# A Mamba-2 layer with a gated feed-forward on one core: input order, gate tiles, output-weight splits and job places changed

## The chip, the core and the metric

The kernel runs on one core of a Trainium2 chip. The metric is the device time in microseconds of one execution; the median of several runs counts. Inputs and outputs lie in device memory, all of it in float32.

## What is computed

For a batch of 2 rows with 512 tokens of 512 channels:

```
proj = x @ in_proj_w.T                      # gate 8192, xBC 10240, dt 128
xBC  = silu(causal_conv4(xBC) + conv_b)     # x 8192, B 8x128, C 8x128
dt   = clip(softplus(dt + dt_bias))
y    = selective scan in chunks of 128 tokens, 128 heads of 64, 8 groups
       (decays exp(cs_l - cs_s), state carried from chunk to chunk) + x * D
out  = rms_norm_by_group(y * silu(gate)) * norm_w @ out_proj_w.T
x1   = layernorm(x + out)
x2   = layernorm(x1 + down(silu(gate(x1)) * up(x1)))     # 1376 hidden channels
```

## The kernel before, in words

The work is cut into 16 units, one for each of 2 batch rows and 8 groups (`u`), and each unit into 4 steps, one for each chunk of 128 tokens (`n = 4u + q`). Every engine has its own hand-written instruction stream, and the streams are tied by semaphores. No planner is at work: `jobs_of(n)` (line 237) lists by hand which tiles of the *next* unit's input projection run in each step, in five places `j[0]` to `j[4]`, and every engine walks through the same list.

A tile is a job: `("c", u, t)` is one of 10 convolution tiles of a unit (8 of x, one of B, one of C), `("g", u, t)` one of 8 gate tiles, `("f", i, x)` a tile of the feed-forward (gate or up), `("x", c)` a transposition of the first layer norm's result. The list `before` (line 235) holds the tiles that run ahead of step 0: 8 gates and 10 convolution tiles of unit 0. Results go to three PSUM banks in turn (`ring`), in the order of the list `order`.

A projection is made of split numbers: ScalarE rounds a weight piece to the matmul's type (`split_hi`, line 610), GpSimd subtracts that from the raw piece (`split_lo`, line 503, the subtraction is line 509), and TensorE runs 12 matmuls for three of the four products (line 1093). SyncE loads pieces five jobs ahead, the splits run three jobs ahead. A convolution tile is emptied by ScalarE with the first tap (line 626), by VectorE with three more taps (line 784) and by ScalarE with the silu (line 634); a gate tile by ScalarE alone (line 639).

A step on TensorE: the tiles of `j[0]`, the B and C products (lines 1202, 1203), for q > 0 the state's output product (line 1208), the tiles of `j[1]` and `j[2]`, for q < 3 the new state (line 1222), the sum of squares (line 1148) and output projection of the step before (lines 1136, 1139, 1142, three passes of 8), the other tiles (ahead of the projection where `late(n)` holds), the transposes of x for the next step (line 1159), and the diagonal product (line 1244), which waits for VectorE's masked scores (line 872).
A step on VectorE: x times dt (line 825), the end of y of the step before (835, 842), taps of `j[0]`, the masked product (848) and B's copy (851), for q > 0 the output product times its decay (885, 888), taps of `j[1]`, squares (879), exponents (864), taps of `j[2]`, the state (895, 897), exponents, in a step with q = 1 the second parts of the output weights (`scale_wo`, line 920), the mean square (904), the scores (872), the accumulation (914) and the taps of `j[3]` and `j[4]`.
GpSimd has products with per-head numbers (523, 531, 538), the rest of y's split (545), the weight splits and the power for the root mean square (553). ScalarE has the decays: a rectifier (694) and exponentials (700).

Output weights, once a unit, in the step with q = 1: for 8 tiles ScalarE writes `hi = round(raw * norm_w)` (line 705), and VectorE writes `raw * norm_w - hi` (line 920). TensorE's third pass (line 1142) waits for these tile by tile.

Prologue: SyncE loads the hidden states in two halves of the channels (all 1024 tokens), the dt weights between them, and the first weight piece (lines 386 to 389). TensorE computes dt for all 1024 tokens (line 1167), then runs `before`. ScalarE and VectorE round the first batch row (lines 710, 941).

Turn between the batch rows: in step 27 (`CPB * (G - 1) - 1`) SyncE loads the second row when the last convolution tile of unit 7 is done (lines 468 to 473), and ScalarE and VectorE round it at their step's end (lines 757 to 762 and 1018 to 1023).

Of the kernel before, what the change touches and what calls it, by code (L numbers as in the profile page):

```python
# [7 lines left out]
F32 = mybir.dt.float32  # L8
# [37 lines left out]
def build(nc, hid_t, hid_rows, w_pieces, w_dt, conv_wb, chan, dt_bias, w_out, ffn_gate, ffn_up, ffn_down,  # L46
          neg_heads, identity, tri, last_row, out, cs_rows, ecs_rows, stat_rows, sums):
    with ExitStack() as ctx:
# [79 lines left out]
        w_dt_in = sem("w_dt_in")  # L128
        hid_in = [sem("hid_in0"), sem("hid_in1")]
        hid_hi = sem("hid_hi")  # L130
        hid_lo = sem("hid_lo")
# [7 lines left out]
        wo_hi = sem("wo_hi")  # L139
        wo_lo = sem("wo_lo")  # L140
        gst_in = [sem("gst_in0"), sem("gst_in1")]
        csg_in = sem("csg_in")
# [92 lines left out]
        before = [("g", 0, t) for t in range(XT)] + [("c", 0, t) for t in range(CT)]  # L235

        def jobs_of(n):


            u, q = divmod(n, CPB)  # L240
            if u + 1 < U:
                c = [[0, 1, 2], [3], [4, 5, 6], [7, 8, 9]][q]
                g = [[0, 1], [2, 3, 4], [5, 6], [7]][q]
                if q == 1:
                    kinds = [("c", c[0]), ("g", g[0]), ("g", g[1]), ("g", g[2])]
                elif q == CPB - 1:
                    kinds = [("c", c[0]), ("g", g[0]), ("c", c[1]), ("c", c[2])]
                else:
                    kinds = [("c", c[0]), ("g", g[0]), ("c", c[1]), ("g", g[1]), ("c", c[2])]
                parts = [[(k, u + 1, t)] for k, t in kinds]  # L250
                return parts + [[]] * (5 - len(parts))
            f = [[("f", i, x) for x in range(2)] for i in range(FT)]
            return {0: [[], [], [], [("x", c) for c in range(CPB)], f[0]],
                    1: [f[1], f[2], [], f[3], []],
                    2: [f[4], f[5], [], f[6], []],
                    3: [f[7], [], [], f[8], []]}[q]

        def late(n):


            return n % CPB == 1 or n == CPB * (G - 1) - 1

# [41 lines left out]
        def _(sp):  # L304
# [49 lines left out]
            def load_chan(u):  # L354
                if u >= 2:
                    sp.wait_ge(xd_done, CPB * (u - 1))
                    sp.wait_ge(wo_lo, XT * (u - 1))
                sp.dma_start(chp[:, u % 2, :, :], chan[u % G]).then_inc(chan_in[u % 2], 16)
# [26 lines left out]

            sp.dma_start(hid_raw[:, 0:2, :], hid_t[:, 0:2, :]).then_inc(hid_in[0], 16)
            sp.dma_start(w_dt_raw, w_dt).then_inc(w_dt_in, 16)
            sp.dma_start(hid_raw[:, 2:4, :], hid_t[:, 2:4, :]).then_inc(hid_in[1], 16)
            load_piece(0)
            sp.dma_start(bias_row, dt_bias.broadcast_to((P, NH))).then_inc(par_in, 16)  # L390
            sp.dma_start(neg_row, neg_heads.broadcast_to((P, NH))).then_inc(par_in, 16)
# [45 lines left out]
            for n in range(NS):  # L437
                u, q = divmod(n, CPB)
                j = jobs_of(n)
                if n + 1 < NS:  # L440
                    load_e(n + 1)
                if n == CPB * (U - 1):
                    sp.wait_ge(y_done, CPB * (U - 1))
                    for c in range(CPB):
                        sp.dma_start(rows[c], sums[:, c, :]).then_inc(rows_in, 16)
                for job in j[0]:
                    load_after(job)
                if q == 0:
                    if u + 2 < U:
                        load_cpar(u + 2)  # L450
                    if u + 1 < U:
                        load_gst(u + 1)
                        load_csg(u + 1)
                for job in j[1]:
                    load_after(job)
                if (n + 1) % CPB and n + 1 < NS:
                    load_ecs(n + 1)
                for job in j[2]:
                    load_after(job)
                if q == 1 and u + 1 < U:  # L460
                    load_chan(u + 1)
                if q == 0 and u:
                    load_wo(u)
                if CPB * (G - 1) < n <= CPB * G:
                    store_acc(n - 1 - CPB * (G - 1))
                for job in j[3]:
                    load_after(job)
                if n == CPB * (G - 1) - 1:

                    sp.wait_ge(conv_mm, cno(G - 1, CT - 1))  # L470
                    for h in range(2):
                        sp.dma_start(hid_room[:, 1, 2 * h:2 * h + 2, :], hid_t[:, 2 * h:2 * h + 2, S:2 * S]
                                     ).then_inc(hid_in[h], 16)
                if CPB * (G - 1) + 1 < n <= CPB * G + 1:
                    reload_acc(n - 2 - CPB * (G - 1))
                for job in j[4]:
                    load_after(job)
# [19 lines left out]
        def _(pool):  # L497
# [43 lines left out]
            def y_rest(n):  # L541
                pool.wait_ge(y_hi, n + 1)
                if n:
                    pool.wait_ge(out_mm, n)
                pool.tensor_tensor(yhl[:, 1, :, :], y[:, :, :], yhl[:, 0, :, :].bitcast(F32), ALU.subtract  # L545
                                   ).then_inc(y_lo, 1)

            def rs(n):
                k = n % 2
# [19 lines left out]
            for n in range(NS):  # L569
# [11 lines left out]
                for job in j[1] + j[2]:  # L581
                    split_after(job)
                if n:
                    rs(n - 1)
# [24 lines left out]
        def _(act):  # L609
# [92 lines left out]
            def scale_wo(u, a, b):  # L702
                for t in range(a, b):
                    act.wait_ge(wo_in[t // 2], 16 * (u + 1))
                    act.activation(wo[:, 0, t, :], wo_raw[:, t, :], ACT.Identity, scale=chp[:, u % 2, 1, t:t + 1]
                                   ).then_inc(wo_hi, 1)

            for h in range(2):
# [25 lines left out]
            for n in range(NS):  # L734
# [21 lines left out]
                evacuate(j[4])  # L756
                if n == CPB * (G - 1) - 1:
                    flush()
# [13 lines left out]
        def _(dve):  # L772
# [143 lines left out]

            def scale_wo(u, a, b):
                for t in range(a, b):
                    dve.wait_ge(wo_hi, u * XT + t + 1)
# [64 lines left out]
            for n in range(NS):  # L984
# [21 lines left out]
                if q == 1:  # L1006
                    scale_wo(u, 0, XT)
                if n:
# [8 lines left out]
                evacuate(j[4])  # L1017
                if n == CPB * (G - 1) - 1:
                    for h in range(2):
# [40 lines left out]
        def _(pe):  # L1060
# [68 lines left out]
            def project_out(n):  # L1129
# [10 lines left out]
                for t in range(XT):  # L1140
                    pe.wait_ge(wo_lo, XT * u + t + 1)
                    mm = pe.matmul(bank(job)[:, :], yhl[:, 0, t, :], wo[:, 1, t, :], start=False,  # L1142
# [21 lines left out]
            pe.wait_ge(w_dt_in, 16)  # L1164
            for c in range(NCH):
                for k in range(KT):
                    mm = pe.matmul(pA[:, c * P:(c + 1) * P], hid_raw[:, k, c * P:(c + 1) * P], w_dt_raw[:, k, :],
# [24 lines left out]
            for n in range(NS):  # L1192
# [4 lines left out]

                run(j[0])
                if q == 0:
                    pe.wait_ge(conv_out, cno(u, CT - 1))  # L1200
# [3 lines left out]
                if q:  # L1204
# [6 lines left out]
                    mm.then_inc(yoff_mm, 1)  # L1211
                run(j[1])
                run(j[2])
                if q < CPB - 1:
# [16 lines left out]
                if not late(n):  # L1231
                    run(j[3])
                run(j[4])
                if n + 1 < NS:
                    x_by_token(n + 1)
# [76 lines left out]
```

## Time and profile before

| what | us |
|---|---|
| median of 3 runs | 1818.03 (1816.43 to 1820.84) |
| the profiled execution: its own time | 1820.69 |
| its span, first to last instruction | 1818.9 |
| TensorE (PE) busy | 1764.2 (97%) |
| VectorE (DVE) busy | 1345.5 (74%) |
| ScalarE (ACT) busy | 1120.5 (62%) |
| GpSimd (POOL) busy | 888.7 (49%) |

PE is TensorE's matmuls, PEld its weight loads, SPq SyncE's queue, which issues the DMAs. In a row of the timeline stand: start in us from the span's start, duration in us, engine, line, operation, output <- inputs, shapes, the number of instructions merged into the row, and in brackets how long the engine had been idle before it and what ended that. A row of the waits view reads: who waited, for whom, us in total, how often, the longest. Over the span the DMA engines move 127 GB/s of device memory traffic.

### The profile page before, as it was taken

What the parts mean: (1) busy time and instruction counts of PE and PEld (TensorE: products, weight loads), DVE (VectorE), ACT (ScalarE), POOL (GpSimd) and SP (SyncE); (2) the same over time, 40 slices, a digit from 0 to 9 for tenths busy, and PEclk for the clock granted to TensorE, in tenths of its full rate; (3) what the DMA queues carried; (4) which work ended last, traced back from release to release, by engine and by line L of the source; (5) the groups of instructions that cost most, each with busy time, mean ns of one, the idle gap of its engine ahead of it and who ended that gap; (6) DMA issues with size and microseconds to landing.
All of it is one profiled execution on the core that took longest, in us unless ns stands there. A gap on an engine that the chain in (4) does not pass through costs nothing. (4 is left out here: it accounts for less than half of the span.)

```text
span 1818.9 us, 25809 instructions
## 1 busy us (share of the span) xinstructions
PE 1764.2 (97%) x9648; PEld 1415.5 (78%) x9648; DVE 1345.5 (74%) x1624; ACT 1120.5 (62%) x1466; POOL 888.7 (49%) x643
## 2 busy tenths in 40 slices
PE   7889999999999999899999999999999999999998
PEld 6678888888878888778888887888888887786583
DVE  4678887888888988789887888888888888563112
ACT  4776757676766667576757576776667676551120
POOL 3345555554554656345555454555645454453140
PEclk9999999999999999999999999999999999899999
DMA  4733535353434435344735343434434343533130
GB/s 142 246 101 105 172 105 172 103 157 111 155 103 144 132 114 168 105 143 128 207 105 170 101 160 101 156 112 130 146 114 160 109 158 94 162 87 100 29 91 23
DMA packets 166524, 232.93 MB, mean 128 GB/s; under 512 B 26272, under 2 KB 98592, under 8 KB 166144
## 3 DMA queue, kind: packets, MB, share of 16 engines
q1 hardware_dynamic: 166400, 231.28, 41.5%
q8 instruction: 78, 1.28, 0.3%
q14 instruction: 46, 0.38, 0.1%
HBM read 224.94 MB, written 6.29 MB: 127 GB/s over the span
## 5 line engine op out<-in xcount | busy, mean ns | idle before, releaser
L1093 PE MATMUL ring<-hid,w 128*128 128x512 f32 (+1 forms) x3984 | 969.6, 398 | 12.1 <-DVE hid L1021 4.6
L1093 PEld LDWEIGHTS ring<-hid,w 128*128 128x128 f32 (+1 forms) x3984 | 742.5, 189 | 186.1 <-issue 27.1
L509 POOL TENSOR_TENSOR w<-w_room,w 128x512 fp32r<-128x512 f32 (+1 forms) x332 | 424.5, 1285 | 481.6 <-ACT w L616 480.4
L784 DVE SCALAR_TENSOR_TENSOR cacc<-ring,cpar,cacc 128x511 f32<-128x511 f32 (+2 forms) x480 | 358.9, 748 | 229.0 <-ACT cacc L626 215.4
L626 ACT ACTIVATE cacc<-ring,cpar 128x512 f32<-128x512 f32 x160 | 123.8, 774 | 228.2 <-PE ring L1093 221.3
L616 ACT ACTIVATE w<-w_room 128x512 fp32r<-128x512 f32 (+1 forms) x332 | 203.7, 620 | 13.1 <-DMA w_room<-ffn_up 6.5
L694 ACT ACTIVATE E<-E 128x1024 f32<-128x1024 f32 x128 | 135.2, 1056 | 102.5 <-DVE E L864 102.4
L634 ACT ACTIVATE xc<-cacc 128x512 f32<-128x512 f32 x160 | 101.0, 631 | 112.1 <-DVE cacc L784 110.2
L864 DVE TENSOR_TENSOR E<-E,pM 128x1024 f32<-128x1024 f32 x128 | 155.1, 1212 | 1.7
L545 POOL TENSOR_TENSOR yhl<-y,yhl 128x1024 fp32r<-128x1024 f32 x64 | 153.7, 2401 | 0.0
L872 DVE TENSOR_TENSOR E<-E,pM 128x1024 f32<-128x1024 f32 x128 | 149.8, 1211 | 0.0
L553 POOL TENSOR_TENSOR small<-small 128x1 f32<-128x1 f32 x64 | 35.2, 549 | 228.9 <-DVE small L904 228.9
L523 POOL TENSOR_TENSOR xD<-xc,chp 128x1024 f32<-128x1024 f32 x64 | 121.5, 1898 | 45.3 <-DVE pB L835 45.3
L531 POOL TENSOR_TENSOR xds<-xdt,gst 128x1024 f32<-128x1024 f32 x48 | 91.4, 1905 | 106.3 <-DVE xdt L825 106.3
L1244 PE MATMUL pB<-E,xdt 128*64 128x128 f32 x2048 | 125.9, 276 | 11.6 <-DVE E L872 11.6
L1136 PE MATMUL ring<-wo,yhl 128*128 128x512 f32 x512 | 134.2, 404 | 0.0
L700 ACT ACTIVATE E<-E 128x1024 f32<-128x1024 f32 x128 | 128.5, 1052 | 0.7
L1244 PEld LDWEIGHTS pB<-E,xdt 128*64 128x64 f32 x2048 | 110.5, 137 | 23.7 <-DVE E L872 15.4
L1142 PE MATMUL ring<-wo,yhl 128*128 128x512 f32 x512 | 126.6, 389 | 0.0
L1139 PE MATMUL ring<-wo,yhl 128*128 128x512 f32 x512 | 126.5, 389 | 0.0
L1139 PEld LDWEIGHTS ring<-wo,yhl 128*128 128x128 f32 x512 | 96.1, 188 | 20.0
L1142 PEld LDWEIGHTS ring<-wo,yhl 128*128 128x128 f32 x512 | 96.1, 188 | 20.0
(103 smaller groups left out, 2105.5 us busy)
## 6 DMA issues: line engine op xcount, KB each, us to landing
w_room<-w_pieces SPq DMA_DIRECT2D x288, 256.0 KB, 2.9
E<-cs_rows SPq DMA_DIRECT2D x128, 512.0 KB, 4.7
wo_room<-w_out SPq DMA_DIRECT2D x64, 512.0 KB, 5.4
ecsb<-ecs_rows SPq DMA_DIRECT2D x96, 256.0 KB, 4.3
w_room<-ffn_gate SPq DMA_DIRECT2D x20, 256.0 KB, 3.1
w_room<-ffn_up SPq DMA_DIRECT2D x20, 256.0 KB, 3.2
wo_room<-hid_t SPq DMA_DIRECT2D x2, 1024.0 KB, 6.2
acc<-hid_rows SPq DMA_DIRECT2D x8, 256.0 KB, 4.5
```

Source lines behind the costliest of these rows:

```text
L509: pool.tensor_tensor(w[:, k, 1, :, 0:r], w_room[:, k, 1, :, 0:r], w[:, k, 0, :, 0:r].bitcast(F32), ALU.subtract).then_inc(w_lo, 1)
L545: pool.tensor_tensor(yhl[:, 1, :, :], y[:, :, :], yhl[:, 0, :, :].bitcast(F32), ALU.subtract).then_inc(y_lo, 1)
L616: act.activation(w[:, k, 0, :, 0:r], w_room[:, k, 1, :, 0:r], ACT.Copy).then_inc(w_hi, 1)
L694: act.activation(ev, ev, ACT.Relu, scale=-1.0).then_inc(relu_done, 1)
L784: dve.scalar_tensor_tensor(out=o, in0=bank(job)[:, 0:S - d], scalar=cpar[:, u % 2, t, TAPS - 1 - d:TAPS - d], in1=o, op0=ALU.mult, op1=ALU ...
L864: dve.tensor_tensor(ev, ev, col.unsqueeze(2).broadcast_to((P, HALF, P)), ALU.subtract).then_inc(seg_done, 1)
L872: dve.tensor_tensor(ev, ev, cbm.unsqueeze(1).broadcast_to((P, HALF, P)), ALU.mult).then_inc(score_done, 1)
L1093: mm = pe.matmul(bank(job)[0:r, :], w[:, wslot(job), x, k, 0:r], hid[:, v, k, :], start=(i == 0), stop=(i == len(passes) - 1))
L1136: pe.matmul(bank(job)[:, :], yhl[:, 0, t, :], wo[:, 0, t, :], start=(t == 0), stop=False)
L1139: pe.matmul(bank(job)[:, :], yhl[:, 1, t, :], wo[:, 0, t, :], start=False, stop=False)
L1142: mm = pe.matmul(bank(job)[:, :], yhl[:, 0, t, :], wo[:, 1, t, :], start=False, stop=(t == XT - 1))
L1244: mm = pe.matmul(pB[k % 2 * HD:(k % 2 + 1) * HD, k // 2 * P:(k // 2 + 1) * P], xdt[:, k, :], E[:, n % 2, k, :], start=True, stop=True)
```

## The change

It does six things:

1. The hidden states of the first batch row are loaded first (two halves of the channels, 512 tokens), then the dt weights and the first piece, then the second row's tokens, with a semaphore of their own (`row_in`), for which TensorE waits before the second half of the dt product.
2. Two gate tiles of unit 1 are put among the first unit's convolution tiles (after the second and after the sixth of them); step 0 keeps three convolution tiles, of which TensorE runs two ahead of the B and C products.
3. Steps 25 to 27 have 5, 5 and 3 tiles instead of 4, 5 and 4; in step 27 TensorE runs all three tiles ahead of the B and C products, and SyncE's loading of the second row moves up accordingly. Step 27 is no longer `late`.
4. In the last step the tiles `f[8]` move from `j[3]` (behind the output projection) to `j[1]` (ahead of the sum of squares).
5. In step 60 the transposes for step 61 move ahead of the tiles in `j[4]`.
6. Of the eight output-weight tiles the last two are split in another way: ScalarE writes `raw * norm_w` over the raw tile, and GpSimd subtracts `hi` from it (`rest_of_wo`). VectorE does six tiles. TensorE waits for the two others by a semaphore of their own.

```diff
+        before.insert(XT + 2, ("g", 1, 0))
+        before.insert(XT + 7, ("g", 1, 1))
...
-                if q == 1:
+                if n == 0:
+                    kinds = [("c", t) for t in c]
+                elif n == CPB * (G - 2) + 1:
+                    kinds = [("c", c[0]), ("g", g[0]), ("g", g[1]), ("g", g[2]), ("g", g[2] + 1)]
+                elif n == CPB * (G - 2) + 2:
+                    kinds = [("c", c[0]), ("g", g[0] + 1), ("c", c[1]), ("g", g[1] + 1), ("c", c[2])]
+                elif n == CPB * (G - 2) + 3:
+                    kinds = [("c", t) for t in c]
+                elif q == 1:
...
-                    3: [f[7], [], [], f[8], []]}[q]
+                    3: [f[7], f[8], [], [], []]}[q]
+        WO_DVE = XT - 2
+        TURN = CPB * (G - 1) - 1
...
-            return n % CPB == 1 or n == CPB * (G - 1) - 1
+            return n % CPB == 1
...
-            sp.dma_start(hid_raw[:, 0:2, :], hid_t[:, 0:2, :]).then_inc(hid_in[0], 16)
+            for h in range(2):
+                sp.dma_start(hid_raw[:, 2 * h:2 * h + 2, 0:S], hid_t[:, 2 * h:2 * h + 2, 0:S]).then_inc(hid_in[h], 16)
             sp.dma_start(w_dt_raw, w_dt).then_inc(w_dt_in, 16)
-            sp.dma_start(hid_raw[:, 2:4, :], hid_t[:, 2:4, :]).then_inc(hid_in[1], 16)
             load_piece(0)
+            sp.dma_start(hid_raw[:, :, S:2 * S], hid_t[:, :, S:2 * S]).then_inc(row_in, 16)
...
+            def rest_of_wo(u):
+                for t in range(WO_DVE, XT):
+                    pool.wait_ge(wo_scaled, (XT - WO_DVE) * u + t - WO_DVE + 1)
+                    pool.tensor_tensor(wo[:, 1, t, :], wo_raw[:, t, :], wo[:, 0, t, :].bitcast(F32), ALU.subtract
+                                       ).then_inc(wo_rest, 1)
...
                 for job in j[1] + j[2]:
                     split_after(job)
+                if q == 1:
+                    rest_of_wo(u)
                 if n:
                     rs(n - 1)
...
+                    if t >= WO_DVE:
+                        act.wait_ge(wo_hi, XT * u + t + 1)
+                        act.activation(wo_raw[:, t, :], wo_raw[:, t, :], ACT.Identity,
+                                       scale=chp[:, u % 2, 1, t:t + 1]).then_inc(wo_scaled, 1)
...
-                for t in range(a, b):
+                for t in range(WO_DVE):
                     dve.wait_ge(wo_hi, u * XT + t + 1)
...
-                    pe.wait_ge(wo_lo, XT * u + t + 1)
+                    if t < WO_DVE:
+                        pe.wait_ge(wo_lo, WO_DVE * u + t + 1)
+                    else:
+                        pe.wait_ge(wo_rest, (XT - WO_DVE) * u + t - WO_DVE + 1)
...
             for c in range(NCH):
+                if c == CPB:
+                    pe.wait_ge(row_in, 16)
...
                 run(j[0])
+                if n in (0, TURN):
+                    run(j[1])
+                if n == TURN:
+                    run(j[2])
...
-                run(j[1])
-                run(j[2])
+                if n not in (0, TURN):
+                    run(j[1])
+                if n != TURN:
+                    run(j[2])
...
+                if n == CPB * (U - 1):
+                    x_by_token(n + 1)
                 run(j[4])
-                if n + 1 < NS:
+                if n + 1 < NS and n != CPB * (U - 1):
                     x_by_token(n + 1)
```

SyncE's second-row load (`hid_room`) stands behind `j[1]`'s loads in step 27 instead of `j[3]`'s; ScalarE and VectorE round that row at the end of step 27 as before. `load_chan` waits for the new semaphores in the new counts.

## Rows read from the trace of the kernel before

**Rows 1.** The page: busy time by engine, and the costliest group of instructions.
```profile
PE 1764.2 (97%) x9648; PEld 1415.5 (78%) x9648; DVE 1345.5 (74%) x1624; ACT 1120.5 (62%) x1466; POOL 888.7 (49%) x643
...
L1093 PE MATMUL ring<-hid,w 128*128 128x512 f32 (+1 forms) x3984 | 969.6, 398 | 12.1 <-DVE hid L1021 4.6
```
**Rows 2.** Waits of TensorE: us in total, times, longest.
```profile
PE pB L1244 <- DVE E L872: 11.6, 16, 0.8
PE pA L1167 <- DMA wo_room<-hid_t: 9.1, 1, 9.1
PE ring L1093 <- DVE hid L1021: 4.6, 1, 4.6
PE pB L1148 <- DVE red L879: 4.0, 2, 3.8
PE pA L1208 <- DVE xdt L825: 3.4, 1, 3.4
...
PE pM L1202 <- DVE E L864: 2.3, 1, 2.3
...
PE ring L1093 <- DVE hid L802: 1.4, 1, 1.4
```
**Rows 3.** Table of stretches: length, busy by engine (count), granted clock, DMA.
```profile
109.78:116.60 6.82, 6.14 (x23) 5.56 (x24) 6.43 (x9) 6.82 (x12) 6.12 (x4) 0.50 0.01 2
765.13:771.96 6.83, 5.12 (x12) 4.05 (x13) 5.16 (x5) 0.21 (x1) 3.76 (x2) 0.50 0.25 97
1642.36:1645.77 3.41, 3.34 (x9) 2.77 (x10) 2.44 (x4) 0.00 (x0) 0.55 (x1) 0.50 0.00 0
```
**Rows 4.** Timeline 690 to 713, step 25 (unit 6, q = 1).
```profile
696.51 2.56 ACT L705 ACTIVATE wo<-wo_room,chp 128x512 fp32r<-128x512 f32 x4
...
700.82 2.53 POOL L509 TENSOR_TENSOR w<-w_room,w 128x512 fp32r<-128x512 f32 x2
...
704.60 5.38 DVE L920 SCALAR_TENSOR_TENSOR wo<-wo_room,chp,wo 128x512 fp32r<-128x512 f32 x8
...
710.13 0.55 POOL L553 TENSOR_TENSOR small<-small 128x1 f32<-128x1 f32 x1 [6.78 <-DVE small L904]
...
712.36 0.88 PE L1244 MATMUL pB<-E,xdt 128*64 128x128 f32 x12 [0.74 <-DVE E L872]
```
**Rows 5.** Timeline 30 to 36, prologue: GpSimd and VectorE.
```profile
32.87 1.68 POOL L509 TENSOR_TENSOR w<-w_room,w 128x512 fp32r<-128x512 f32 x1 [1.81 <-ACT w L616]
33.43 2.20 DVE L961 SCALAR_TENSOR_TENSOR E<-y,E 128x1024 f32<-128x1024 f32 x1
```
**Rows 6.** Lines 936 and 784: duration in ns min/median/max, first and last start.
```profile
L936 DVE TENSOR_SCALAR acc<-acc,bag,ln_rstd x12: 545/546/1508, 818.5 to 1815.9; 128x512 f32<-128x512 f32 x12
...
L784 DVE SCALAR_TENSOR_TENSOR cacc<-ring,cpar,cacc x480: 739/748/753, 48.0 to 1542.5; 128x511 f32<-128x511 f32 x160
```
**Rows 7.** Timeline of ScalarE, 0 to 12: first rounding of the hidden states.
```profile
5.85 1.06 ACT L710 ACTIVATE hid<-wo_room 128x1024 fp32r<-128x1024 f32 x1 [3.84 <-DMA wo_room<-hid_t]
```
**Rows 8.** Timeline 80 to 107: step 0's exponents and scores, step 1's first tile.
```profile
82.63 2.35 DVE L864 TENSOR_TENSOR E<-E,pM 128x1024 f32<-128x1024 f32 x2
...
99.33 2.35 DVE L872 TENSOR_TENSOR E<-E,pM 128x1024 f32<-128x1024 f32 x2
...
103.63 3.06 PE L1093 MATMUL ring<-hid,w 128*128 128x512 f32 x12
```
**Rows 9.** Timeline 740 to 768: step 27 and the turn.
```profile
743.64 1.95 PE L1208 MATMUL pA<-xc,prev 128*128 128x128 f32 x16
...
749.17 1.21 DVE L879 TENSOR_REDUCE red<-pB 128x128 f32<-128x1024 f32 x1
...
757.77 2.01 ACT L700 ACTIVATE E<-E 128x1024 f32<-128x1024 f32 x2
...
763.36 1.99 ACT L761 ACTIVATE hid<-hid_room 128x1024 fp32r<-128x1024 f32 x2
...
766.85 1.65 PE L1093 MATMUL ring<-hid,w 128*128 128x512 f32 x3 [4.59 <-DVE hid L1021]
```

More of the change, by code:

```diff
@@ L129, in build @@
         hid_in = [sem("hid_in0"), sem("hid_in1")]
+        row_in = sem("row_in")
         hid_hi = sem("hid_hi")
@@ L140, in build @@
         wo_lo = sem("wo_lo")
+        wo_scaled = sem("wo_scaled")
+        wo_rest = sem("wo_rest")
         gst_in = [sem("gst_in0"), sem("gst_in1")]
@@ L356, in load_chan @@
                     sp.wait_ge(xd_done, CPB * (u - 1))
-                    sp.wait_ge(wo_lo, XT * (u - 1))
+                    sp.wait_ge(wo_lo, WO_DVE * (u - 1))
+                    sp.wait_ge(wo_scaled, (XT - WO_DVE) * (u - 1))
                 sp.dma_start(chp[:, u % 2, :, :], chan[u % G]).then_inc(chan_in[u % 2], 16)
@@ L457, in _ @@
                     load_ecs(n + 1)
+                if n == TURN:
+                    sp.wait_ge(conv_mm, cno(G - 1, CT - 1))
+                    for h in range(2):
+                        sp.dma_start(hid_room[:, 1, 2 * h:2 * h + 2, :], hid_t[:, 2 * h:2 * h + 2, S:2 * S]
+                                     ).then_inc(hid_in[h], 16)
                 for job in j[2]:
@@ L467, in _ @@
                     load_after(job)
[L468 to L473, printed above, removed]
                 if CPB * (G - 1) + 1 < n <= CPB * G + 1:
@@ L756, in _ @@
                 evacuate(j[4])
-                if n == CPB * (G - 1) - 1:
+                if n == TURN:
                     flush()
@@ L915, in add_out, with scale_wo @@
                                          in1=acc[:, q, :], op0=ALU.mult, op1=ALU.add).then_inc(acc_done, 1)
-            def scale_wo(u, a, b):
-                for t in range(a, b):
+            def scale_wo(u):
+                for t in range(WO_DVE):
                     dve.wait_ge(wo_hi, u * XT + t + 1)
@@ L1006, in _ @@
                 if q == 1:
-                    scale_wo(u, 0, XT)
+                    scale_wo(u)
                 if n:
@@ L1017, in _ @@
                 evacuate(j[4])
-                if n == CPB * (G - 1) - 1:
+                if n == TURN:
                     for h in range(2):
@@ L1198, in _ @@
                 run(j[0])
+                if n in (0, TURN):
+                    run(j[1])
+                if n == TURN:
+                    run(j[2])
                 if q == 0:
```

## The prediction

> **What bounds the kernel now.** I read the page first, then TensorE's waits, then the timeline around each wait. The page says that TensorE is busy for 1764.2 us of a span of 1818.9 [rows 1]. The change takes no matmul away, so all it can win is the 55 us in which TensorE is idle, and time at a lowered clock. The list of TensorE's waits [rows 2] says where the idle time lies: 9.1 us once at the start, 11.6 us in 16 short waits of at most 0.8 us for VectorE's masked scores (line 872), and five single waits of 1.4 to 4.6 us: 2.3 and 3.4 at the first two steps, 4.6 at the turn from the first batch row to the second, 1.4 and 3.8 in the last unit. The table of stretches adds a second price: after the waits of 3.4, 4.6 and 3.8 us the granted clock is 0.50, the lower of its two levels (1.2 of 2.4 GHz), for 3.41 to 6.83 us [rows 3]; a stretch costs half of what TensorE works in it: some 3.1, 2.6 and 1.7 us.
>
> A tile of the input projection is 12 matmuls, 969.6 us over 3984 of them, so 2.9 us, or 2.8 where tiles follow each other.
>
> **Start.** TensorE's first matmul waits 9.1 us for all 2.25 MB of the hidden states and the dt weights [rows 2]. The first 1 MB was in at 5.85, when ScalarE began on it [rows 7]; so 1.25 MB took 3.2 us, and a quarter MB some 0.65. After the change 1.25 MB are needed first: 6.5 us. The second row (1 MB behind a quarter MB of weights) is then due at some 9.7, and the first row's dt product covers its landing; without that cover the matmuls would wait for it and the gain would be nothing. I take 2.4 us, since the contiguous pieces get smaller (ends: 0 if they land no earlier, and 3.2). Everything up to the convolution follows in program order and moves along.
>
> **Tiles at the first convolution and step 0.** Two gate tiles go ahead (5.6 us), so the last convolution tile of the prologue, and VectorE's first exponents behind it, come 5.6 - 2.4 = 3.2 us later: they end at 82.63 + 2.35 + 3.2 = 88.2 [rows 8]. In step 0 two convolution tiles now run ahead of the B and C products, which covers the 2.3 us wait there. But VectorE's chain from the exponents to the end of step 0's scores took 16.7 us (84.98 to 101.68), and now has one more tile's taps in it (three of 748 ns [rows 6]), because the third tile has moved ahead of the state update. So step 0's diagonal product starts at 88.2 + 18.9 = 107.1 and ends some 109.0, against 103.63: 5.4 us later, with the same 23 tiles done in both kernels. TensorE has one tile, the state products and the transposes for that time and waits some 13 us in three pieces. On the other side, VectorE is no longer late at step 1: the wait of 3.4 and its 3.1 us of clock go, and a new stretch of half clock costs 1.7 to 3.4. Together with the start: 5.4 - 6.5 + 2.4 = **+1.3** (ends -3 and +5).
>
> **Two of eight output-weight tiles to GpSimd.** This happens once in each of 16 units. VectorE loses two of eight operations of line 920, which take 5.38 us together [rows 4]: 1.34 us less, right ahead of the scores for which TensorE waits 0.74 us. Taken alone, that would end the 15 waits of this kind (the sixteenth is step 0's). ScalarE gets two more operations: its four take 2.56 us, so its weight rounding for the next two tiles comes some 1.3 us later. GpSimd does these two splits next, and only then the two new subtractions, which wait for ScalarE. In the kernel before, its splits end at 703.35, and line 920 starts at 704.60; GpSimd then sits idle for 6.78 us until 710.13. So line 920 has never run beside GpSimd. With ScalarE 1.3 us later, GpSimd's splits end at 704.6, and its two subtractions (about 1.28 us each) lie right on line 920.
>
> What does that cost? Line 961 is the nearest row, the same VectorE operation with both tensors in SBUF. It was issued at 33.43 while a GpSimd subtraction ran to 34.55, and took 2.20 us, 1.08 of them after that end [rows 5]; GpSimd's own, issued while VectorE was at such an operation, took 1.68. Line 936 takes 546 ns in the median and 1508 once, at 818.5, beside a subtraction of line 509 [rows 6]. Line 784, which reads PSUM, takes 739 to 753 ns in all its 480 runs, with GpSimd busy or not. So an operation that reads SBUF alone stands still while GpSimd's runs. Each subtraction then costs line 920 about 1.28 less the 0.1 to 0.2 us that a blocked operation saves after its release: 2.2 us for both, against 1.34 saved. The scores come **0.9 us later** than now, and nothing behind them hides it: TensorE has a third pass that waits for the same tiles and 1 us of transposes left. Bounds: -0.74 (no blocking: the wait goes) and +1.24 (2 x 1.28 - 1.34); I take +0.9 because line 961 is nearest. The offsets of these rows repeat in 14 units (the last unit's differ and TensorE doesn't wait there; unit 0's is in the part above): 14 x 0.9 = **+12.6**. Behind the two subtractions GpSimd's queue holds the power for the root mean square (line 553), for which the accumulation behind the scores waits: it waits for VectorE itself now, 6.78 us, so that costs nothing. Behind ScalarE's two stand the outputs of a convolution and a gate tile, 1.3 us later; the ring has three banks and TensorE needs theirs two tiles on, so that is covered too; without the cover each unit would lose up to that 1.3 us.
>
> The Trainium skill, page "SBUF — State Buffer", section "Who interferes with whom", has a rule against this edit: a VectorE instruction with two SBUF inputs contends with a GpSimd instruction that reads SBUF, and the one issued second is blocked for the whole of the other. By that rule alone, with nothing saved after the release, a unit would lose 1.24 us and the 14 units 17. The rows of lines 961 and 936 agree with it; no run shows it on line 920 yet.
>
> **The turn (step 27).** Five tiles instead of four run in step 25, and step 27 keeps the three convolution tiles, all ahead of the state's output product (line 1208). So the second row's loading starts earlier, but it was not late: ScalarE rounds it at 763.36 because its exponentials ended at 759.78 and one tile followed [rows 9]. Now line 1208, and VectorE's work behind it, begins 2 tiles, 5.6 us, later. From its start: 1.8 us of products, two operations of 1.2, one tile's taps 2.2 and the sum of squares 1.2: 7.6 us, while TensorE has nothing to run before the square sum and waits for some 6. Then, as before, 9.4 us from the squares' end (750.38) to the exponentials' end (759.78), 2.0 us of rounding, and 1.5 us to the first tile: 20.5 us instead of 23.2. With the 5.6 the step has 26.1 us; its fourth tile (2.8) is run elsewhere. 26.1 + 2.8 - 23.2 = 5.7 us lost; the 2.6 us at half clock that follow the wait now are gained, since a lowered clock would fall into matmuls with a wait behind them. **+3** (ends 0 and +5.7). SyncE now waits for the last convolution tile ahead of the loads that follow tiles 2 and 3; weights are loaded five tiles ahead, 14 us, which covers that.
>
> **Last unit.** At step 60 eight transposes move into the wait of 1.4 us: **-1.0** (ends 0, -1.4). At step 63 two tiles move ahead of the square sum, into the wait of 3.8 us. VectorE's sums stand behind these tiles' product now, so 0.7 + 1.2 us remain as a wait of 2.0; 1.8 us and the 1.7 at half clock go: **-3.5** (ends -1.8, -5.5).
>
> **Sum.** 1.3 + 12.6 + 3 - 1 - 3.5 = +12.4. The profiled execution took 1820.69 us (span 1818.9), 2.7 over the median of 1818.03. Against its own time that gives 1833; against the median, 1830.
>
> **Rivals.**
> *VectorE keeps its port.* Line 920's operations overlap each other by 0.07 us (744 ns long, 0.67 apart). If GpSimd gets no turn among them, its second subtraction ends at about 711.1, TensorE's third pass waits for it instead, and the diagonal product starts where it does now. 14 x 0, and the rest sums to -0.2: **1818**. For it: no row has two such VectorE operations without a semaphore between them. Against: at 33.43 and in line 936 GpSimd's went first as soon as it was there.
> *No blocking, or GpSimd done in time (the other side).* In steps with q = 1: if line 920 runs on beside GpSimd, or the subtractions fall into the 1.25 us before 704.60, TensorE's 0.74 us go in 14 units. It decides at a delay of under 0.5 us for line 920 in all. -10.4 - 0.2: **1807**. For it: line 784 beside GpSimd. Against: rows 5.
> *The moved tiles win.* If VectorE's chain is shorter than I add up at steps 0 and 27, the waits of 2.3, 3.4 and 4.6 go with 5.7 us of clock: 16, and 2.4 of the start, against +12.6 - 4.5: some -10, **1808**. It decides where VectorE has the squares by the end of line 1208 in step 27. Against: its own operations in a row need 5.8 us after it.
>
> **Chances.** Slower as forecast 0.59, port kept 0.17, no blocking 0.14, moved tiles 0.10. That gives faster 0.24, same 0.17, slower 0.59 (0.3%, about what a measurement of this kernel can tell from no change, is 5.5 us). The forecast's own range is 1824 to 1841: 14 x 1.24 = 17.4 with +5 at the turn and +4 at the start, less 3 at the end. The whole range goes down to the faster cases: 1806 to 1841.
>
> **What would show it.** Right: line 920 at over 744 ns in one or two operations of each unit, with GpSimd's new line starting beside it; TensorE's wait ahead of line 1244 or in line 1142 over 0.74 us in 14 units; first matmul at 6.5 to 7; some 13 us of waits before 109; a wait of about 6 at the square sum of step 27. Wrong: line 920 at 744 throughout and no wait ahead of line 1244, or line 1208 of step 27 followed by no wait.

## The result and the profile after

The changed kernel takes 1831.63 us in the median of 6 runs (1829.60 to 1833.73), the kernel before 1818.83 in its 6 (1816.05 to 1820.84). The ratio is 1.0073, with a 95% interval of 1.0060 to 1.0086: **slower by 13 us**, as forecast (1830). The profiled execution took 1831.98 us, its span is 1830.2, 11.3 longer than before.

The page of the changed kernel, as [rows 1]:

```profile
PE 1774.6 (97%) x9648; PEld 1412.9 (77%) x9648; DVE 1356.9 (74%) x1592; ACT 1141.9 (62%) x1498; POOL 944.0 (52%) x675
...
L1177 PE MATMUL ring<-wo,yhl 128*128 128x512 f32 x512 | 137.3, 399 | 5.4 <-DVE wo L952 5.4
```

VectorE has 32 instructions fewer and is busy for 11 us *more*; what it still does has become longer. TensorE's waits say who pays, as [rows 2] (line 1289 is the old 1244, the diagonal product; 1183 the old 1148, the sum of squares; 1177 the old 1142, the third pass; 1204 the old 1167, dt; 1249 the old 1208, the state's output product; 1265 the old 1222, the new state; 1194 the old 1159, the transposes; 1125 the old 1093, the tiles; 952 the old 920, 904 the old 872, 911 the old 879, 929 the old 897, 1053 the old 1021):

```profile
PE pB L1289 <- DVE E L904: 8.3, 15, 1.4
PE pB L1183 <- DVE red L911: 8.1, 3, 6.0
PE pA L1204 <- DMA prev<-w_dt: 7.0, 1, 7.0
PE ring L1177 <- DVE wo L952: 5.4, 32, 0.4
PE pA L1265 <- issue: 4.3, 1, 4.3
...
PE pA L1194 <- DVE prev L929: 4.0, 1, 4.0
...
PE ring L1125 <- DVE hid L1053: 2.1, 1, 2.1
```

The third row is the start, 2 us shorter. The fourth is new: the third pass of the output projection now waits for the six tiles that VectorE kept (four times in unit 0, twice in each of units 1 to 14), while the wait for the scores (first row) has not gone: it is 0.49 us in most units where it was 0.74. Step 25, as [rows 4], shows why. First the timeline of GpSimd and VectorE, then the two lines alone in that step (duration in ns, minimum, median and maximum):

```profile
708.07 2.56 POOL L529 TENSOR_TENSOR w<-w_room,w 128x512 fp32r<-128x512 f32 x2 [1.32 <-ACT w L644]
...
710.48 6.15 DVE L952 SCALAR_TENSOR_TENSOR wo<-wo_room,chp,wo 128x512 fp32r<-128x512 f32 x6
...
710.58 3.52 POOL L571 TENSOR_TENSOR wo<-wo_room,wo 128x512 fp32r<-128x512 f32 x2
...
716.77 0.55 POOL L579 TENSOR_TENSOR small<-small 128x1 f32<-128x1 f32 x1 [2.68 <-DVE small L936]
```

```profile
L952 DVE SCALAR_TENSOR_TENSOR wo<-wo_room,chp,wo x6: 737/742/1789, 710.5 to 715.9; 128x512 fp32r<-128x512 f32 x6
...
L571 POOL TENSOR_TENSOR wo<-wo_room,wo x2: 1743/1774/1804, 710.6 to 712.3; 128x512 fp32r<-128x512 f32 x2
```

Six operations now take 6.15 us, where eight took 5.38 [rows 4]: GpSimd's splits (line 529) end just as line 952 starts, and its two subtractions (line 571) fall right onto it.

TensorE at the other places, from its timeline (step 0, the turn, the last step):

```profile
95.81 3.75 PE L1265 MATMUL pA<-xds,bT 128*128 128x512 f32 x4 [4.33 <-issue]
103.53 1.97 PE L1194 MATMUL pA<-ident,xc 128*128 128x128 f32 x8 [3.97 <-DVE prev L929]
106.92 3.68 PE L1289 MATMUL pB<-E,xdt 128*64 128x128 f32 x32 [1.42 <-DVE E L904]
...
757.90 1.95 PE L1249 MATMUL pA<-xc,prev 128*128 128x128 f32 x16
765.84 0.59 PE L1183 MATMUL pB<-small,red 128*128 128x1 f32 x2 [5.99 <-DVE red L911]
...
778.41 4.34 PE L1125 MATMUL ring<-hid,w 128*128 128x512 f32 x12 [2.09 <-DVE hid L1053]
...
1659.11 0.38 PE L1183 MATMUL pB<-small,red 128*128 128x1 f32 x2 [1.91 <-DVE red L911]
```

And three of the stretches at the lower clock, in the columns of [rows 3] (three more, of 3.41 us each, begin at 59.57, 779.78 and 1564.85):

```profile
93.70:110.77 17.07, 9.57 (x45) 6.25 (x46) 12.05 (x17) 12.42 (x17) 3.60 (x3) 0.50 0.38 78
762.72:769.54 6.82, 3.70 (x10) 3.02 (x11) 6.58 (x10) 2.23 (x4) 1.28 (x1) 0.50 0.02 8
1660.42:1663.84 3.42, 3.42 (x10) 2.64 (x9) 1.54 (x2) 0.00 (x0) 0.00 (x0) 0.50 0.00 0
```

**Where the time went**, read as the distance between the two traces at the same piece of work: +0.4 us when step 1's third pass starts (129.43 against 129.04); +2.1 at the diagonal product behind it (134.75 against 132.65); 16.8 at the diagonal product of unit 14 (1509.57 against 1492.80), of which the turn is 4.7 and units 1 to 14 are 10.0; 13.1 at the square sum of step 62 (1629.77 against 1616.67); 11.3 after the last step's and at the end.

### The profile page after: what moved, and what is told of

Read it like the earlier page. It is cut to its first block and busy times, and to the rows that moved or that the text cites. A ratio compares the mean times of both kernels' runs of the same rounds, so it can differ in the third digit from the quotient of the medians.

```text
span 1830.2 us, 25842 instructions
## 1 busy us (share of the span) xinstructions
PE 1774.6 (97%) x9648; PEld 1412.9 (77%) x9648; DVE 1356.9 (74%) x1592; ACT 1141.9 (62%) x1498; POOL 944.0 (52%) x675
## 3 DMA queue, kind: packets, MB, share of 16 engines
q8 instruction: 78, 1.28, 0.3%
## 5 line engine op out<-in xcount | busy, mean ns | idle before, releaser
L1177 PE MATMUL ring<-wo,yhl 128*128 128x512 f32 x512 | 137.3, 399 | 5.4 <-DVE wo L952 5.4
L1168 PE MATMUL ring<-wo,yhl 128*128 128x512 f32 x512 | 135.6, 407 | 0.0
L1171 PE MATMUL ring<-wo,yhl 128*128 128x512 f32 x512 | 127.4, 391 | 0.0
```

What stands on the lines that cost most here:

```text
L1168: pe.matmul(bank(job)[:, :], yhl[:, 0, t, :], wo[:, 0, t, :], start=(t == 0), stop=False)
L1171: pe.matmul(bank(job)[:, :], yhl[:, 1, t, :], wo[:, 0, t, :], start=False, stop=False)
```

## The experiments

All ratios are to the kernel before, timed on the same chip; 0.001 is 1.8 us. Each kernel has its own line numbers, so go by the tiles' names in the rows. The quoted expectations call experiment 7 e7, and so on. The theory: GpSimd's two subtractions stop VectorE's line 952 each time they meet, and this is most of the loss. Its rivals: VectorE is not stopped and the loss is at steps 0 and 27, or it comes from ScalarE's two more operations.

**1. The output weights back to VectorE** (in the changed kernel):

```diff
-        WO_DVE = XT - 2
+        WO_DVE = XT
```

> The changed kernel with all eight output-weight tiles split by VectorE again, all else kept. Port theory (two GpSimd subtractions hold the port that line 952 needs, 0.75 us a unit): units 1 to 5 and 8 to 14 go back to 96.6 us each, 12 x 0.75 + unit 6 and 7 some 1 = 10 us less, 1821 us; all its tiles at 744 ns. Rival (the tiles moved at step 0 and at the turn make the loss, the units only show it): within 3 us of the changed kernel, 1829 or more.

1819.49 us, ratio 1.0018 (1.0008 to 1.0027). Against 1.0073, this part is worth 0.0055, **10 us** (some 3 us to either side). The waits in the third pass are gone, and a unit takes 96.62 us again.

**2. The output weights alone** (the kernel before, with part 6 of the change and nothing else):

```diff
+        WO_DVE = XT - 2
...
+                if q == 1:
+                    rest_of_wo(u)
```

> The kernel before with nothing but the output-weight edit. Port theory: 14 x 0.75 = 10.5 us and up to 1 in unit 0 over the kernel before, 1830 us; TensorE's waits in steps with q = 1 split into some 0.3 us in the third pass and some 0.5 ahead of the diagonal product, and the diagonal product starts 8.5 us after line 952's first operation instead of 7.76. Rival (VectorE's saving of 1.34 us counts in full, the other parts lose): 1808 us.

1829.16 us, ratio 1.0066 (1.0047 to 1.0086). TensorE in step 25, which has four tiles here:

```profile
711.28 1.21 PE L1166 MATMUL ring<-wo,yhl 128*128 128x512 f32 x4
712.65 0.49 PE L1166 MATMUL ring<-wo,yhl 128*128 128x512 f32 x1 [0.16 <-DVE wo L941]
713.31 0.96 PE L1166 MATMUL ring<-wo,yhl 128*128 128x512 f32 x3 [0.17 <-DVE wo L941]
714.11 1.04 PE L1183 MATMUL pA<-ident,xc 128*128 128x128 f32 x8
715.64 1.97 PE L1268 MATMUL pB<-E,xdt 128*64 128x128 f32 x32 [0.49 <-DVE E L893]
```

The same pass and the transposes behind it in the kernel before:

```profile
708.76 1.98 PE L1142 MATMUL ring<-wo,yhl 128*128 128x512 f32 x8
710.58 1.04 PE L1159 MATMUL pA<-ident,xc 128*128 128x128 f32 x8
```

The third pass takes 2.83 us (711.28 to 714.11) instead of 1.82 (708.76 to 710.58); the waits listed are only a third of that 1.0, the rest lies in the longer operations around them (0.49 for one matmul, 1.21 for four). The pass takes part of the wait for the scores (0.49 instead of 0.74). Together 0.75 a unit: from one unit's third pass to the next it is 97.37 us where it was 96.62.

**3. GpSimd's subtractions ahead of its two splits** (the changed kernel; the power for the root mean square moves with them):

```diff
+                first = q == 1 and u + 1 < U
+                if first:
+                    rest_of_wo(u)
+                    rs(n - 1)
                 for job in j[1] + j[2]:
                     split_after(job)
```

> The changed kernel with GpSimd's order changed in units 0 to 14: its two subtractions come right behind y's rest, the power for the root mean square next, the weight splits of the two middle tiles last. No instruction more or less, on any engine. Port theory: GpSimd is idle during line 952, whose six operations take 739 to 745 ns each, 4.05 us in all, and TensorE's wait of 0.74 us goes with the 0.75: 14 x 1.5 = 21 us less than the changed kernel, 1811 us, unit period 95.9. Rival A (ScalarE's two more operations, or the time that GpSimd itself needs, make the loss): no change, 1829 to 1834. Rival B (the subtractions only meet another VectorE operation instead): units at 96.6, 1821.

1805.07 us, ratio 0.9936 (0.9917 to 0.9955), below what I expected: the two traces are 26.6 us apart instead of 21. The rest is unit 0, which had this meeting too (its diagonal product comes 2.2 us earlier), and two stretches at half clock, at the turn and in the last step, that this execution lacks (1.6 to 1.8 us each). The two lines over the whole run, and GpSimd in step 25:

```profile
L956 DVE SCALAR_TENSOR_TENSOR wo<-wo_room,chp,wo x96: 743/746/749, 125.6 to 1582.4; 128x512 fp32r<-128x512 f32 x96
...
L571 POOL TENSOR_TENSOR wo<-wo_room,wo x32: 1266/1292/1320, 121.7 to 1576.5; 128x512 fp32r<-128x512 f32 x32
...
696.68 2.54 POOL L571 TENSOR_TENSOR wo<-wo_room,wo 128x512 fp32r<-128x512 f32 x2
...
700.46 4.06 DVE L956 SCALAR_TENSOR_TENSOR wo<-wo_room,chp,wo 128x512 fp32r<-128x512 f32 x6
```

They never meet, and no operation of either is lengthened. The waits in the third pass and ahead of the diagonal product are gone but for one of 1.4 us (step 0's), and a unit takes 95.81 us: 0.81 less than before the change. ScalarE has the same two more operations as in the changed kernel, so these cost TensorE nothing. The same instructions in another order on GpSimd are 1.56 us a unit apart.

**4. Four tiles for GpSimd** (the changed kernel):

```diff
-        WO_DVE = XT - 2
+        WO_DVE = XT - 4
```

> The changed kernel with four instead of two of the eight tiles given to GpSimd. Port theory: GpSimd has four subtractions and its two weight splits in the stretch of line 952, each of which gets its turn between two operations of VectorE; together they need some 9 us where VectorE alone needed 5.4, so a unit gets 2 to 3 us longer than in the changed kernel (97.4): 1860 to 1875 us. Rival (VectorE's time counts, the port does not): VectorE is done 1.3 us earlier in each unit, 1810 to 1820.

1863.42 us, ratio 1.0259 (1.0238 to 1.0279). Step 25:

```profile
731.16 0.85 PE L1177 MATMUL ring<-wo,yhl 128*128 128x512 f32 x3
733.10 0.96 PE L1177 MATMUL ring<-wo,yhl 128*128 128x512 f32 x3 [1.08 <-DVE wo L952]
734.24 0.50 PE L1177 MATMUL ring<-wo,yhl 128*128 128x512 f32 x1 [0.18 <-POOL wo L571]
735.48 0.50 PE L1177 MATMUL ring<-wo,yhl 128*128 128x512 f32 x1 [0.74 <-POOL wo L571]
```

Twice the tiles cost 34 us more by the ratios (0.0186): both engines are late for the pass now. But only about half of it is the meeting itself. A unit in which the clock stays up takes 98.64 us, 1.27 more than in the changed kernel; the rest goes with seven stretches at half clock (34.1 us in all, 32.2 of them TensorE's work, so some 16 us of cost) that come with the pass's waits (2 us in step 25) in seven units. So the expected range was hit, but not by the 2 to 3 us a unit that it was made of.

**5. The turn as before** (steps 25 to 27 and SyncE's loading as in the kernel before, all else changed):

```diff
-                elif n == CPB * (G - 2) + 1:
...
-            return n % CPB == 1
+            return n % CPB == 1 or n == TURN
...
-                if n in (0, TURN):
+                if n == 0:
                     run(j[1])
```

> The changed kernel with the turn as it was before (tiles of steps 25 to 27, their place in step 27, SyncE's loading of the second row). Theory (VectorE's chain behind the state's output product starts two tiles later in step 27 and nothing covers it): the wait of 6.0 us at the square sum goes, the first tile of the second row waits 4.6 again with its lowered clock, step 25 gets its wait for the scores back (0.5): 4.7 - 0.5 = 4.2 us less, 1827 us. Rival (the moved tiles win at the turn): 1832 or more.

1826.87 us, ratio 1.0039 (1.0027 to 1.0051): the turn's new order costs some 6 us by the ratios, 4.7 by the traces of the two kernels. The wait of 4.59 for the rounded row is back, that of 5.99 has gone.

**6. Step 0 as before** (no gate tiles among the first ones, step 0's list and places as before; the start stays changed):

```diff
-        before.insert(XT + 2, ("g", 1, 0))
-        before.insert(XT + 7, ("g", 1, 1))
...
-                if n == 0:
-                    kinds = [("c", t) for t in c]
...
-                if n in (0, TURN):
+                if n == TURN:
                     run(j[1])
```

> The changed kernel with the tiles ahead of and in step 0 as before, the input order kept. Theory (one more tile's taps in VectorE's chain of step 0, no tiles left on TensorE to cover it): the waits of 4.3, 4.0 and 1.4 us ahead of 107 go, those of 2.3 and 3.4 come back at 83 and 108; the diagonal product of step 1 starts some 3.5 us earlier, at about 131 instead of 134.8: 1828 us. Rival (the gain of the input order is lost with the moved tiles): no earlier, 1831.

1825.53 us, ratio 1.0041 (1.0030 to 1.0053): 6 us less than the changed kernel. The diagonal product of step 1 comes at 130.15 instead of 134.75, and the distance stays at these 4.6 us up to the turn. So these tiles cost more than they cover: their waits of 9.7 us and 17 us at half clock take the place of 2.3 and 3.4 with 3.41 at half clock (from 108.72), and make unit 0's collision of GpSimd and VectorE worse (next section).

**7. The parts that paid** (the kernel before, with the input order, step 60's transposes, the output weights in the order of experiment 3, and `f[8]` in `j[2]`, which is ahead of the sum of squares too). Against experiment 3:

```diff
-        before.insert(XT + 2, ("g", 1, 0))
-        before.insert(XT + 7, ("g", 1, 1))
...
-                    3: [f[7], f[8], [], [], []]}[q]
+                    3: [f[7], [], f[8], [], []]}[q]
...
-            return n % CPB == 1
+            return n % CPB == 1 or n == TURN
...
-                if n in (0, TURN):
-                    run(j[1])
-                if n == TURN:
-                    run(j[2])
```

> What should win: the kernel before with the input order, the transposes of step 60, the output weights with GpSimd's subtractions ahead, and the feed-forward tiles of the last step in the third place of the list (TensorE as in the change, VectorE takes its sum of squares ahead of their product). Theory, from the kernel before (1818.8): start -2.1, 15 waits of 0.74 = -11.1, step 60 -3.7, step 63 the whole wait of 3.8 and 1.7 of clock -5.5: 1796 us. Rival (TensorE's other waits grow once these go): 1805 or more.

1795.57 us, ratio 0.9865 (0.9845 to 0.9886), as expected; but 3.0 of the 24.8 us between the traces lie at step 60, where the trace of the kernel before has a stretch of lower clock (experiment 10). The last step gains 5.6 us here, where the changed kernel gained 1.8.

**8. Another order at the turn** (experiment 7, and in step 27 one gate tile behind the three convolution tiles, all in their old places; SyncE loads the second row once the gate tile is done, and ScalarE rounds it ahead of its decays):

```diff
+                elif n == TURN:
+                    kinds = [("c", t) for t in c] + [("g", g[0])]
...
                     rectified(n + 1, 1)
+                    if n == TURN:
+                        for h in range(2):
+                            act.wait_ge(hid_in[h], 32)
+                            act.activation(hid[:, 0, 2 * h:2 * h + 2, :], hid_room[:, 1, 2 * h:2 * h + 2, :], ACT.Copy
+                                           ).then_inc(hid_hi, 1)
                     decays(n + 1)
```

> As the run with the kept parts, and the turn in another way: step 27 has its three convolution tiles in the first three places, behind the state's output product, and the gate tile last; SyncE loads the second row behind the gate tile, and ScalarE rounds it ahead of its exponentials. Theory: VectorE's taps are all done ahead of the scores, the rounding no longer waits for the exponentials (3.3 us): the wait of 4.6 at the turn shrinks to some 1 us and the lowered clock (2.6) goes: 6 us less than the run with the kept parts, 1790 us. Rival (the second row's landing or the scores end last there anyway): within 2 us of that run.

1789.84 us, ratio 0.9835 (0.9818 to 0.9853). The tiles stay behind line 1240 (the state's output product), where they cover VectorE's squares, and the rounding no longer stands behind the exponentials; no stretch at half clock is left there. Which of the two gives how much was not run apart:

```profile
735.89 1.95 PE L1240 MATMUL pA<-xc,prev 128*128 128x128 f32 x16
737.59 8.45 PE L1120 MATMUL ring<-hid,w 128*128 128x512 f32 x36
745.88 0.28 PE L1178 MATMUL pB<-small,red 128*128 128x1 f32 x2
...
755.02 3.02 PE L1120 MATMUL ring<-hid,w 128*128 128x512 f32 x12 [0.53 <-DVE hid L1048]
```

**9. Step 0 by ScalarE's order** (experiment 8, and in step 0 the first tap ahead of the decays, the last tiles' outputs ahead of the next step's decays):

```diff
+            evacuate(jobs_of(0)[0])
             for h in range(2):
                 rectified(0, h)
             decays(0)
...
-                    decays(n + 1)
+                    if n:
+                        decays(n + 1)
                 evacuate(j[3])
                 evacuate(j[4])
+                if not n:
+                    decays(1)
```

> e8 with one more thing: in step 0 ScalarE takes the first tap of the first tile ahead of the decays, and the outputs of the tiles of j[3] and j[4] ahead of the decays of step 1. Theory (the chain of VectorE and ScalarE sets the length of step 0): B's copy comes some 4 us earlier, the diagonal product of step 0 some 2.9 us earlier, and the 3.45 us of waiting at step 1 and its 3.1 us at half clock go: 8 to 9 us less than e8's 1790, 1781. Rival (another wait takes the place, since the scores of step 1 need decays that now come later): within 2 us of e8, 1788 or more.

1785.78 us, ratio 0.9825 (0.9811 to 0.9840), the lowest time here, though its interval overlaps that of experiment 8. Between the two theories: B's copy came 4.3 us earlier (86.29 against 90.60) as the theory had it, but the diagonal product only 1.1 (98.64 against 99.75); the 3.45 us and the half clock at step 1 are gone, and a wait of 1.86 took their place. From step 1's diagonal product on its trace is 5.6 us ahead of experiment 8's:

```profile
98.64 1.97 PE L1282 MATMUL pB<-E,xdt 128*64 128x128 f32 x32
...
113.01 1.96 PE L1258 MATMUL pA<-xds,bT 128*128 128x512 f32 x4 [1.86 <-DVE xD L919]
```

**10 and 11. Steps 60 and 63 alone** (each in the kernel before; step 60's edit, then step 63's):

```diff
+                if n == CPB * (U - 1):
+                    x_by_token(n + 1)
                 run(j[4])
-                if n + 1 < NS:
+                if n + 1 < NS and n != CPB * (U - 1):
                     x_by_token(n + 1)
```
```diff
-                    3: [f[7], [], [], f[8], []]}[q]
+                    3: [f[7], f[8], [], [], []]}[q]
```

> The kernel before with one thing alone: in step 60 the eight transposes for step 61 move ahead of the tiles of j[4]. The prediction had -1.0 for it; the trace after shows -3.7 over that stretch, of which 1.0 is the transposes and some 3 a stretch of lowered clock at 1560 that is gone. Theory A (the lowered clock follows the wait of 1.4 us, so that the shorter wait takes it away): no lowered clock at 1560, 3.5 to 4 us less than before. Theory B (the stretch went with something earlier, in another part of the change): the stretch stays, 1.0 less than before.

1817.15 us in 12 runs, ratio 0.9993 (0.9984 to 1.0002). In its profile the lower clock at 1560 is gone, as theory A has it, and the distance to before grows from -0.95 to -4.70 us over that stretch. But the runs on both sides give -1.3 us only, and the trace of the next run, which leaves step 60 alone, has none there either. First the stretch in the kernel before, then experiment 11:

```profile
1560.44:1567.27 6.83, 6.07 (x14) 4.78 (x15) 0.69 (x1) 1.83 (x3) 0.00 (x0) 0.50 0.43 170
...
1543.17:1549.99 6.82, 5.44 (x10) 3.06 (x11) 5.17 (x7) 3.03 (x3) 4.62 (x3) 0.50 0.85 273
1549.99:1570.00 20.01, 18.16 (x114) 14.75 (x113) 9.54 (x13) 12.00 (x16) 4.29 (x4) 1.00 0.53 163
1642.15:1645.57 3.42, 3.42 (x10) 2.64 (x9) 1.55 (x2) 0.00 (x0) 0.00 (x0) 0.50 0.01 2
```

So this stretch comes and goes from execution to execution: of the three profiled executions with step 60 as it was, the kernel before has 6.83 us of it, experiment 2 has 3.41 (from 1569.58) and experiment 11 has none. None of the ten with the edit has one, so the edit may take it away; but it does not give the 3.5 to 4 us of theory A, since the interval is -2.9 to +0.4. Neither theory stands as written. The 1.0 that was forecast for the moved transposes lies within what these runs can tell.

> The kernel before with one thing alone: in the last step the two tiles f[8] move from behind the output projection to ahead of the sum of squares. The prediction had -3.5: 1.8 of the wait of 3.8 and 1.7 of the half clock behind it. Theory A (as the trace after shows): the wait becomes 1.9 us, the stretch at half clock stays, 1.8 less than before. Theory B (the stretch stayed only for a reason from elsewhere in the change): no half clock at the sum of squares, 3.5 less.

1814.52 us in 11 runs, ratio 0.9983 (0.9974 to 0.9993), -1.3 to -4.7 us. Its trace goes with theory A: a wait of 1.9 and half clock behind it still (last row above). Yet the traces of experiments 3 to 6 have the same edit and the same wait of 1.9, and no half clock behind it: this stretch, too, comes in some executions only.

## Why the prediction was right, step by step

**Output weights: mechanism right, +10.0 instead of +12.6.** Line 952 is stopped, as line 961's row told [rows 5]: twice a unit, 1789 ns instead of 743, 1.05 us each. The forecast had 2.2 us for both and it is 2.1; VectorE is 0.77 late (6.15 for 5.38, less than the 0.9 of the sum), and TensorE loses 0.75, since it waits in another place and then has the same transposes left. Thirteen of the 14 units pay it; in step 25 (unit 6) a fifth tile of the turn's new order covers all but 0.2. That this loss is the meeting, and not the operations that part 6 adds, is shown by experiments 1 to 3. The Trainium skill, page "SBUF — State Buffer", section "Who interferes with whom", says that the second of two such instructions is blocked for the whole of the other: the trace agrees on the blocking, while the price is 1.05 us of the other's 1.28, and the 14 units lose 10.0 instead of the 17 that the rule alone gave. (The upper bound of 1.24 a unit is 1.22 by its own terms.)

**Rival "VectorE keeps its port": wrong, in one point half right.** GpSimd did get its turn among back-to-back operations. But it was not first each time, either: it took turns with VectorE.

**Rival "no blocking": wrong here, yet one queue position away.** Its price (0.74 a unit) is what experiment 3 measured (0.81). I had named 1.25 us of slack ahead of line 920 as its condition; it needs GpSimd to take these two ahead of its splits.

**Rival "The moved tiles win": wrong.** Its condition, squares done by the end of the state's output product in step 27, is missed by 5.99 us of waiting; experiments 5 and 6 put the moved tiles at a loss of some 6 us in either place.

**Start and step 0: +2.1 for +1.3.** The first matmul starts at 7.00, 2.06 earlier (forecast 2.4). Step 0's diagonal product starts at 106.92 (forecast 107.1); the 13 us of waits ahead of it are 9.7, because the work between them ran at half clock for 17 us, longer than the 1.7 to 3.4 us of cost that I put in: 9.57 us of TensorE's work lie there, so some 4.8 us. (The kernel before has 3.41 us at half clock behind its wait of 2.3, from 85.88, which the sum left out.) Until step 1's third pass the sum is +0.4. What I missed is unit 0's output weights (+1.7): its third pass waits four times (0.40, 0.16, 0.17, 0.16), and twice in experiment 6, without the gate tiles. I had left unit 0 out of the 14.

**Turn: +4.7 for +3.** The wait for the squares is 5.99 (forecast some 6), and from line 1249's start to the first tile of the second row it is 20.5 us, as added up (757.90 to 778.41). What failed is the clock: I booked 2.6 us as gained because a lower clock would fall into matmuls with a wait behind them. It fell there and again behind the second wait (for 3.41 us from 779.78), so only a part was gained. That second stretch was this execution's: the traces of experiments 3, 4 and 6, with the same turn, have the first alone.

**Last unit: -5.5 for -4.5, with two errors that cancel.** Step 63: the wait became 1.91 (forecast 2.0), but the half clock behind it stayed in this execution (not in those of experiments 3 to 6): -1.8, the upper end of my range. Step 60: -3.7 in the trace, while experiment 10 measures -1.3 for the edit; the rest goes with a stretch of lower clock that the profiled execution of before had and that of experiment 11 did not, and that my sum did not count.

**The sum:** 2.1 + 10.0 + 4.7 - 3.7 - 1.8 = +11.3, forecast +12.4. That it comes so close is in part luck: the output weights (-2.6) and step 60 (-2.7) came out below the forecast, and the start (+0.8), the turn (+1.7) and step 63 (+1.7) above it. The medians differ by 12.8, their ratio gives 13.3. The parts measured one by one (10.0, 6.2, 5.8, -1.3 and -3.1 by their ratios, and -2.1 for the start, by the trace alone) add up to 15.5; each of the first five has an interval of 1.6 us or more to either side, and unit 0's meeting is counted in two of them (experiments 1 and 6). The input order was not run by itself.

## What to carry to other kernels

Before work is given to an engine with idle time, look for *when* it will run and what runs on the engine it shares with at that time: here the same two subtractions cost 0.75 us a unit behind two other instructions in GpSimd's queue and win 0.81 ahead of them. A tile moved ahead to fill a wait uncovers the place it came from; put the chain that it delays (here VectorE's and ScalarE's to the squares and scores) beside what it covers. And a gain of a few microseconds that hangs on a stretch of lower clock in one profiled execution needs a second execution before it is counted.

## What was unexpected of the hardware

- **Turns at the meeting.** VectorE's durations in step 25 begin 746, 1789, 1789 ns and go on undisturbed at 737 to 742; GpSimd's two take 1804 and 1743 ns beside 1266 to 1320 when alone (experiment 3). So each of the two operations waited for the other engine's one, in alternation: 2.1 us lost by VectorE and about 1 us by GpSimd. With four tiles VectorE's *median* is 1775:

```profile
L952 DVE SCALAR_TENSOR_TENSOR wo<-wo_room,chp,wo x64: 739/1775/1795, 125.0 to 1640.5; 128x512 fp32r<-128x512 f32 x64
```

- **The clock is not the same from run to run.** Of 23 runs of the kernel before on one chip, the 8 with a mean granted clock of 0.990 took 1818.2 to 1821.4 us and the 5 with 0.994 took 1814.2 to 1816.4. Stretches at half clock come at waits, but not at the same ones each time: one lies at the wait of 1.4 us at 1561 in the profiled execution of before, none at the same wait (1.4 us at 1558.85) in that of experiment 11.
- **Half clock for 17 us.** With three waits of 1.4 to 4.3 us close together at step 0 the clock was 0.50 from 93.70 to 110.77. It differs here too: with the same waits but for the second (4.0 to 4.7) experiment 5 has 17.07 us, experiment 1 13.65, and experiments 3 and 4 have 3.41 and 6.83 with full clock between them. Single waits of 3.4 to 6 us come with 3.41 to 10.24 us of half clock (10.24 in experiment 1, at the wait of 6.0), and in experiment 4 stretches of 3.41 or 6.83 us come in seven units with no longer wait near them than 1.1 us.
